# A pipelined two-layer convolution block on one core: the output's second term scaled by ScalarE and added by DMA, and the work between turns placed elsewhere

## The diff under test

- p + scale * q was one VectorE instruction a unit (`p_plus_q`). Now q alone is loaded, ScalarE scales it in place (`scale_q`), and a DMA that adds, issued by GpSimd, brings p onto it (`add_p`). The transpose back and the copy out come one unit later; q has four buffers in place of two.
- ScalarE writes one tile from h (`offset`) where it wrote two (`offset_and_x1`); the constant that differs is added by `scale_q`.
- SyncE issues the loads of the next unit before it waits for the stores of p and q. The first rows of h for a turn are loaded at the end of the turn before.
- The pairs of the first chunks move from GpSimd to VectorE, between the steps of the statistics (`first_pairs`, `second_pairs`), the further row sums stay on GpSimd but run before the turn begins (`first_sums`).
- The per-partition range and the first part of the statistics (copy of the Gram matrix, variance) move into the last unit of a turn.

```diff
                 sp.wait_ge(tail_done, unit + 1)
                 apart()
-                sp.dma_start(q_dram[unit], ut[:, hf, :]).then_inc(pq_stored[hf], 16)
-                sp.wait_ge(x1_summed[hf], 16 * (n + 1))
+                sp.dma_start(q_dram[unit], logs[:, hf, 3, :]).then_inc(pq_stored[hf], 16)
+                sp.wait_ge(p_summed[hf], 16 * (n + 1))
                 apart()
-                sp.dma_start(p_dram[unit], x1t[:, hf, :]).then_inc(pq_stored[hf], 16)
...
-                u, ud = 2 * nC + hf, 2 * nd + hf
-                began = first and k == 0
+                nb, nd = n - 16, n - 48
+                ud = 2 * nd + hf
                 if A:
                     sp.wait_ge(xa_used, 2 * n + hf + 1)
                     apart()
@@ -266,14 +272,16 @@
                     apart()
                     sp.dma_start(xb[:, hf, :, :], x_sub[2 * nb + hf]).then_inc(xb_loaded[hf], 16)
                 if Ds:
-                    if began and hf == 0:
-                        for p in pq_stored:
-                            sp.wait_ge(p, 32 * CHUNKS * (s - 2))
-                            apart()
-                    sp.wait_ge(o_filled, 2 * ud)
+
+                    sp.wait_ge(o_filled, 2 * ud + 2)
                     apart()
-                    sp.dma_start(pd[:, hf, :], p_dram[ud]).then_inc(pq_loaded[hf], 16)
-                    sp.dma_start(qd[:, hf, :], q_dram[ud]).then_inc(pq_loaded[hf], 16)
+                    sp.dma_start(qd[:, 2 * k + hf, :], q_dram[ud]).then_inc(q_loaded[2 * k + hf], 16)
+
+            def half_chunk(s, i, k, hf, A, Bs, Cs, Ds, first, last):
+                n = 16 * s + 2 * i + k
+                nb, nC, nd = n - 16, n - 32, n - 48
+                u = 2 * nC + hf
+                began = first and k == 0
...
-                if Ds and hf == 0 and not began:
+                if Ds and hf == 1 and not began:
+
                     sp.wait_ge(o_copied, 4 * nd + 1)
                     apart()
                     sp.dma_start(out_chunk[nd - 1], o_sb[:, 1 - k, :, :]).then_inc(o_stored[1 - k], 16)
+
+                if hf == 0:
+                    loads(s, i, k, 1, A, Bs, Ds)
+                elif k == 0:
+                    loads(s, i, 1, 0, A, Bs, Ds)
+                elif not last:
+                    loads(s, i + 1, 0, 0, A, Bs, Ds)
                 if Cs and not began:
                     store_pq(u - 2, nC - 1, hf)
 
             def turn(s, A, Bs, Cs, Ds):
-                if Cs:
-                    for p in h_stored:
-                        sp.wait_ge(p, 16 * PAIRS * (s - 1))
+                if (A or Bs):
+                    loads(s, 0, 0, 0, A, Bs, False)
+                if Ds:
+                    for hf in range(2):
+                        store_pq(32 * (s - 2) - 2 + hf, 16 * (s - 2) - 1, hf)
+                    for p in pq_stored:
+                        sp.wait_ge(p, 32 * CHUNKS * (s - 2))
                         apart()
-                    first = 16 * (s - 2)
-                    if some(64 * (s - 2)):
-                        sp.wait_ge(odd_filled, 64 * (s - 2))
-                    apart()
-                    for m in range(2):
-                        for hf in range(2):
-                            load_rows(first + m, 1 - m, hf)
+                    loads(s, 0, 0, 0, False, False, True)
...
                     apart()
                     sp.dma_start(h_dram[n - 17], h_out[:, 1, :, :].rearrange("p r c -> p (r c)")
                                  ).then_inc(h_stored[1], 16)
+
+                    for p in h_stored:
+                        sp.wait_ge(p, 16 * PAIRS * s)
+                        apart()
+                    if Cs:
+                        sp.wait_ge(odd_filled, 64 * (s - 1))
+                        apart()
+                    for hf in range(2):
+                        for m in range(2):
+                            load_rows(n - 32 + m, 1 - m, hf)
                 if Ds:
...
-            def first_pairs(m, hf, load):
-
...
+            def add_p(unit, at):
+
+                pool.wait_ge(q_scaled, unit + 1)
+                apart()
+                g.dma_start(qd[:, at, :], p_dram[unit], accum_op=ALU.add).then_inc(sum_ready[at], 16)
+
+            def sum_p(unit, hf):
 
                 pool.wait_ge(tail_done, unit + 1)
                 apart()
-                g.dma_start(x1t[:, hf, :], logs[:, hf, 4, :], accum_op=ALU.add).then_inc(x1_summed[hf], 16)
+                g.dma_start(ut[:, hf, :], logs[:, hf, 4, :], accum_op=ALU.add).then_inc(p_summed[hf], 16)
+
+            def first_sums(image, hf, behind):
+
+                if hf == 0:
+                    if behind:
+
+                        pool.wait_ge(log_ready[3], 32 * image)
+                        apart()
+                    g.memset(t2[:, :, ROWS - 2:ROWS, :], 0.0).then_inc(pool_done, own.one())
+                    g.memset(t4[:, :, ROWS - 4:ROWS, :], 0.0).then_inc(pool_done, own.one())
+                for m in range(2):
+                    if m == 1:
+
+                        pool.wait_ge(t_ready[8], 34 * image + 2 * hf + 1)
+                        apart()
+                    more_row_sums(1 - m, hf, 34 * image + 2 * hf + m + 1, 34 * image + 2 * m + hf + 1)
 
             def turn(s, A, Bs, Cs, Ds):
...
+                            u = 32 * image + 4 * i + 2 * k + hf
+                            begin = first and k == 0 and hf == 0
+                            if Cs and not begin and not (last and k == 1 and hf == 1):
+                                half_chunk(i, k, hf)
+                            if Ds:
+                                add_p(u - 32, 2 * k + hf)
+                            if Cs and not begin and not (last and k == 1 and hf == 1):
+                                sum_p(u - 1, 1 - hf)
+                pair(0, True, False)
+                with own.loop(1, PAIRS - 1, POOL_PAIR if Cs else 0) as i:
+                    pair(i, False, False)
+                pair(PAIRS - 1, False, True)
                 if Bs:
                     pool.wait_ge(range_in, s)
                     apart()
                     g.partition_all_reduce(rr[:, 2:4], rr[:, 0:2], 128, RMAX).then_inc(range_out, 1)
                 if Cs:
-                    sum_x1(32 * (s - 1) - 1, 1)
+                    sum_p(32 * (s - 1) - 2, 0)
+                if Bs:
+                    first_sums(s - 1, 0, Cs)
+                if Cs:
+                    sum_p(32 * (s - 1) - 1, 1)
+                if Bs:
+                    first_sums(s - 1, 1, False)
 
             images(lambda lo, hi: own.loop(lo, hi, POOL_IMAGE), turn)
...
-            def turn_back(unit, hf, d):
+            def turn_back(unit, i, at, d):
+
                 if d == 0:
-                    pe.wait_ge(sum_ready, unit + 1)
+                    pe.wait_ge(sum_ready[at], 16 * (i + 1))
                 pe.wait_ge(o_copied, 2 * unit + d + 1)
                 for r in range(4):
-                    ins = t.transpose(o_ps[:, r * CH:(r + 1) * CH], pd[:, hf, (4 * d + r) * W:(4 * d + r + 1) * W],
+                    ins = t.transpose(o_ps[:, r * CH:(r + 1) * CH], qd[:, at, (4 * d + r) * W:(4 * d + r + 1) * W],
                                       ident[:, :])
                 ins.then_inc(o_filled, 1)
...
-                if Ds:
-                    turn_back(2 * nd + hf, hf, 0)
+                if Ds and not first:
+                    turn_back(2 * nd + hf - 1, *behind(8 * (s - 3) + i, k, hf), 0)
                 if A:
                     gram_rows(n, hf, 1)
                 if Bs:
                     mix_x(nb, 2 * hf + 1)
-                if Ds:
-                    turn_back(2 * nd + hf, hf, 1)
+                if Ds and not first:
...
-            def offset_and_x1(unit, n, hf):
+            def offset(unit, n, hf):
 
                 act.wait_ge(odd_filled, 2 * unit + 2)
                 if some(32 * n):
                     act.wait_ge(pq_stored[hf], 32 * n)
-                a.activation(ut[:, hf, :], odd[:, :], ACT.Identity, bias=col[:, NEGMIN:NEGMIN + 1]).then_inc(ut_ready, 1)
-                a.activation(x1t[:, hf, :], odd[:, :], ACT.Identity, bias=col[:, XK + hf:XK + hf + 1],
-                             scale=col[:, XS + hf:XS + hf + 1]).then_inc(x1_ready, 1)
-
-            def square_contrasts(unit, hf, steps):
+                a.activation(ut[:, hf, :], odd[:, :], ACT.Identity, bias=col[:, XK + hf:XK + hf + 1],
+                             scale=col[:, XS + hf:XS + hf + 1]).then_inc(ut_ready, 1)
+
+            def scale_q(i, k, hf):
+
+                at = 2 * k + hf
+                act.wait_ge(q_loaded[at], 16 * (i + 1))
+                a.activation(qd[:, at, :], qd[:, at, :], ACT.Identity, bias=col[:, KD + hf:KD + hf + 1],
+                             scale=col[:, NE + hf:NE + hf + 1]).then_inc(q_scaled, 1)
+
...
                 tail = Cs and not first
+                if Ds:
+                    scale_q(8 * (s - 3) + i, k, hf)
                 if tail:
```

(176 more changed lines are left out.)

34 lines of the change are left out of this document (15 added, 19 removed).

## The computation

```python
x = x + _L0_conv_ref(_gn(x), gamma0)      # softmax(x^T x) mixes the channels
x = x + _L1_conv_ref(_gn(x), w1, b1, w2, b2, gamma, beta, moving_mean, moving_var)

def _L1_conv_ref(x, w1, b1, w2, b2, gamma, beta, moving_mean, moving_var):
    x = (x - xmin) / (xmax - xmin + EPS)                       # range of the whole image
    measures = stack([_box_sum(x, k) for k in (2, 4, 8, 16)])
    log_m = log(measures + EPS)
    alphas = einsum('bhwcs,s->bhwc', log_m, lr_c) / sum(lr_c ** 2)
    excite = sigmoid(relu(alphas.mean(axis=(1, 2)) @ w1 + b1) @ w2 + b2)
    # sim: cosine of log_m and its fitted line, over the scales
    alpha_norm = (alphas - moving_mean) / sqrt(moving_var + BN_EPS) * gamma + beta
    return sim * sigmoid(alpha_norm) + (1.0 - sim) * x * excite[:, None, None, :]
```

## Baseline

| what | value |
| --- | --- |
| median of three runs | 6612.71 us (6608.85 to 6625.27) |
| the profiled execution | 6632.39 us; span 6630.7 us; mean granted clock of TensorE 0.909 |
| busy, share of the span | TensorE 76%, weight loads 70%, VectorE 82%, ScalarE 72%, GpSimd 27% |
| DMA | 1344.72 MB, mean 203 GB/s |
| the chain of waits that ended last | TensorE 31%, ScalarE 18%, DMA 17%, issue 16%, VectorE 14%, GpSimd 3% |
| its largest lines | box sums (L530) 12%, x load for work A 7%, accumulating DMA into x1t 6% |
| the range is taken (turn ends) | first of 8 at 416.6 us, last at 5690.3 us |
| one unit in the steady part | two successive accumulating DMAs on the chain start at 2500.54 and 2542.31 us, two units apart: 20.9 us |
| one gap between turns | last `gated` on VectorE before the range at 2665.56 us, the first box sum on the chain at 2749.59 us |

### Profiler output for the unedited kernel

One profiled execution on the slowest core, in us unless ns is written; L12 is line 12 of the kernel. 1 busy time (PEld: TensorE's weight loads), 2 busy tenths in 40 slices (PEclk: granted clock), 3 DMA queues, 4 the chain that ended last, 5 costly groups with the idle time before them and its releaser, 6 DMA issues.

```text
span 6630.7 us, 108223 instructions
## 1 busy us (share of the span) xinstructions
PE 5047.4 (76%) x35320; PEld 4635.9 (70%) x35320; DVE 5429.1 (82%) x6453; ACT 4779.8 (72%) x5203; POOL 1760.3 (27%) x1201
## 2 busy tenths in 40 slices
PE   6968887688858888588867888588876877466643
PEld 5757776688848888578857888588866777466642
DVE  1349998699968999699987999699997999599961
ACT  0118887588858888488866888488876888588851
POOL 0022222422233222322214222322214222333310
PEclk9989999899979999799989999799988999788865
DMA  3635554577756777477756777477765666455556
GB/s 115 196 123 169 177 176 150 163 241 245 246 166 204 248 248 241 134 250 249 248 181 195 249 251 242 134 240 251 247 196 176 220 222 223 131 187 180 183 184 228
DMA packets 874519, 1344.72 MB, mean 203 GB/s; under 512 B 38704, under 2 KB 694096, under 8 KB 857936
## 3 DMA queue, kind: packets, MB, share of 16 engines
q1 hardware_dynamic: 837456, 1208.16, 53.2%
q0 software_dynamic: 36864, 134.23, 10.7%
HBM read 671.16 MB, written 536.87 MB: 182 GB/s over the span
## 4 chain that ended last, share of the span: by engine, by line
PE 31%; ACT 18%; DMA 17%; issue 16%; DVE 14%; POOL 3%; SPq 1%; DVEq 0%; ACTq 0%; POOLq 0%
PE even L530 12%; DMA xa<-in_x_dram 7%; DMA x1t<-logs 6%; PE h_ps L511 5%; PE g_ps L488 4%; ACT logs L706 3%; PE odd L530 2%; PE even L532 2%; ACT logs L735 2%; DMA hr<-h_scratch 2%; DVE ut L1013 2%; DMA qd<-q_scratch 2%; PE g_ps L489 2%; ACT logs L722 2%; ACT odd L706 2%
## 5 line engine op out<-in xcount | busy, mean ns | idle before, releaser
L530 PE MATMUL even<-band,t 128*128 128x128 f32 x12288 | 1891.2, 286 | 470.5 <-ACT logs L706 313.2
L530 PEld LDWEIGHTS even<-band,t 128*128 128x128 f32 x12288 | 1660.9, 201 | 525.0 <-issue 448.9
L387 POOL TENSOR_TENSOR t<-t 128x1024 f32<-128x1024 f32 (+3 forms) x800 | 1339.6, 1686 | 1157.6 <-DVE logs L997 1114.6
L706 ACT ACTIVATE logs<-even,col 128x1024 f32<-128x1024 f32 x512 | 571.0, 1115 | 945.5 <-PE even L530 944.8
L511 PE MATMUL h_ps<-mix,xt 128*128 128x256 f32 x4096 | 994.2, 386 | 183.3 <-ACT xt L693 182.6
L428 POOL DMA_DIRECT2D x1t<-logs x256 | 226.4, 884 | 2933.4 <-DVE ut L1013 2863.6
L511 PEld LDWEIGHTS h_ps<-mix,xt 128*128 128x128 f32 x4096 | 737.5, 190 | 313.6 <-ACT xt L693 233.3
L488 PE MATMUL g_ps<-xa 128*128 128x257 f32 x2048 | 652.5, 401 | 259.5 <-DMA xa<-in_x_dram 259.4
L532 PE MATMUL even<-band,t 128*128 128x128 f32 x4096 | 791.9, 275 | 0.0
L892 DVE CUSTOM_DVE_ANT_0 h_out<-h_ps,shift,mx 128x512 f32<-128x512 f32 x512 | 382.9, 748 | 361.3 <-PE h_ps L511 356.7
L532 PEld LDWEIGHTS even<-band,t 128*128 128x128 f32 x4096 | 621.9, 192 | 0.0
(11 more groups left out here) (184 smaller groups left out, 10311.4 us busy)
## 6 DMA issues: line engine op xcount, KB each, us to landing
xa<-in_x_dram SPq DMA_DIRECT2D x256, 512.0 KB, 4.6
xb<-in_x_dram SPq DMA_DIRECT2D x256, 512.0 KB, 5.5
h_scratch<-h_out SPq DMA_DIRECT2D x128, 1024.0 KB, 7.0
hr<-h_scratch SPq DMA_DIRECT2D x256, 512.0 KB, 6.4
q_scratch<-ut SPq DMA_DIRECT2D x256, 512.0 KB, 2.7
x1t<-logs POOLq DMA_DIRECT2D x256, 512.0 KB, 5.1
p_scratch<-x1t SPq DMA_DIRECT2D x256, 512.0 KB, 3.1
pd<-p_scratch SPq DMA_DIRECT2D x256, 512.0 KB, 6.0
```

The source lines that it names most:

```text
L387: ins = g.tensor_tensor(dst[:, hf, d:d + n, :], src[:, hf, d:d + n, :], src[:, hf, e:e + n, :], ALU.add)
L530: ins = t.matmul(o, src[:, hf, at, :], band[:, which, :], start=True, stop=(which < 3))
L706: a.activation(dst, src[:, :], ACT.Ln, bias=col[:, EPSR:EPSR + 1]).then_inc(log_ready[which], 1)
```

## Forecast, written ahead of the run

The prediction took VectorE to set the pace inside turns, with TensorE standing still between them. Turn starts 249, units 213 and last turn 50 us summed to 512 us, giving 6100 us, range 5960 to 6330.

## On the chip

Faster: a run takes 3.4% less time than it did.

The changed kernel takes 6395.80 us (6393.4 to 6398.0) against 6618.86 us (medians of four runs each): a ratio of 0.9664, interval 0.9647 to 0.9681. It is faster by 223 us, not by the 512 us that were forecast, and the time lies above the range.

The account below looks back on a forecast made before the run.

Parts of the forecast that it names:

- the sum for the turn starts: Between turns: removing 217.5 us of waits for GpSimd's row sums and 72 us for x, less 41 us on VectorE, nets 249 us.
- The last turn: Last turn, 280 us for about 32 units with two buffers: four buffers should give some 50 us.
- Units: Inside the turns: 0.95 of VectorE's 1.29 us for p + q gained in each of 224 units, 213 us.
- The sentence on the loads: Inside the turns: x loads no longer stand behind a store that waits for the accumulating DMA; no separate size given.
- the one on VectorE: Inside the turns: VectorE loses p + q, 1.29 us a unit.
- VectorE sets the pace: Inside a turn VectorE sets the pace, busy 447.1 of 460 us in the steady stretch of a full turn.
- That ScalarE's load stays: Inside the turns: ScalarE trades x1 for the scaling, so its load is unchanged.
- 224 units: The units that had both works, each expected to gain 0.95 us, 213 us in all.
- The first x load: At turn starts: the load that waited behind the p and q stores is hoisted, about 9 us at each of eight, 72 us.
- The added cost: In each gap VectorE gains four pair operations of at most 1.29 us, 41 us.
- The way to the other side: Added accumulations in one software queue fill the DMA: 224 units lose 2.8 us each, 627 us, near 6730 us; slower 0.06.

## Review

### Why the prediction was wrong

The direction held, the sum didn't: 512 us were forecast, 239 us stand between the two profiled executions (223 us by the medians). The main cause of the gain is two things: the x loads issued ahead of the stores (142 us when made alone in the kernel before), and the box sums of a turn that no longer wait for GpSimd's row sums at its start (the seven gaps between turns 2 to 9 became 119 us shorter). The step that failed most is the sum for the turn starts: 249 us were forecast and 122 came. The last turn, forecast to gain 50 us, lost 32, and the units gained about 150 us of 213. A unit is one of the 32 steps of a turn, its period the time from one to the next, and a gap the way from the last unit of a turn to the first of the next; all four works run in turns 3 to 7, the full turns.

- *Units: 0.95 of the 1.29 us that VectorE's p + q took were to be gained in each of 224 units, 213 us, put down first to VectorE losing p + q.* The sentence on the loads was right, the one on VectorE wrong. With only the x loads moved the periods fell from 20.77 to 19.41 us in turn 2 and from 21.13 to 20.42 us in turns 3 to 7; the whole change has 19.36 and 20.39. An instruction of the same size given back to VectorE in the changed kernel cost 0.1 us a unit (20.47 to 20.54 us). The trace of before could have told the two apart. Its chain in a full turn, start and us:

```profile
3008.73 5.47 DMA x1t<-logs
...
3015.01 5.53 DMA xa<-in_x_dram
...
3022.17 1.80 PE even L530 x16
```

  The x load came on the chain right after the accumulating transfer, because SyncE's one order put it behind a store that waits for that transfer. And turn 2, which never had p + q on VectorE, ran at 20.77 us, hardly better than the full turns at 21.13 us: VectorE was not what held it.

- *"VectorE sets the pace", so relief there becomes time.* VectorE was busy 97%, and with the loads moved 99%, so it was a limit, at 20.4 us. A second one stood at the same place. The chain of the changed kernel in a full turn, start and us:

```profile
2702.62 1.23 ACT qd L739
2703.85 0.18 ACT ut L732
...
2704.84 1.12 ACT logs L725
...
2706.09 2.04 PE even L545 x16
...
2710.11 1.05 ACT logs L750
2711.16 0.98 ACT odd L725
...
2722.53 1.79 PE even L545 x16
```

  ScalarE's scaling of q (line 739) comes first in a unit, and the logarithm (line 725) that the next box sum waits for comes behind it. That ScalarE's load stays was true (18.5 us a unit in turn 4, before and after), but the place of an instruction in a ring that two engines take turns in matters, not only the load. Without the scaling the full turns took 19.78 us. What holds them there, above the 19.36 us of turn 2, was not tried.

- *224 units.* These are the units of turns 3 to 9. Turns 8 and 9 are 64 of them; they have no x loads for work A, and turn 9 none at all. They gained nothing (8 us lost together). In turn 9 the change to the unit was mainly p + q off VectorE and the scaling onto ScalarE, and it went from 19.92 to 19.96 us. Why turn 8 became 0.2 us slower is open; without the scaling it took 19.87 us. It is luck that the total came nearer: 44 of the 150 us came in turn 2, which the forecast left out.

- *Turn starts: 249 us, 31 us at each of eight.* The waits to be removed were counted too high, and the cost added on VectorE too low. The forecast added 150.8 us that TensorE's matmuls and 66.7 us that its weight loads waited for GpSimd. The two are the same time: the two waits of the weight loads are those of the last two starts, where the matmuls wait as well. The trace of before, in the third gap (from `quadratic`, an instruction of VectorE in each unit, in the turn's last one) and at the last start; line 488 of TensorE works on x, line 530 makes the box sums:

```profile
2662.03 1.22 DVE L970 TENSOR_TENSOR logs<-logs 128x1024 f32<-128x1024 f32 x1
2714.01 0.29 DVE L1305 COPY shift<-shift 128x256 f32<-128x256 f32 x1
2724.07 1.23 PE L488 MATMUL g_ps<-xa 128*128 128x257 f32 x2 [9.00 <-DMA xa<-in_x_dram]
2744.43 3.78 PE L530 MATMUL even<-band,t 128*128 128x128 f32 x16 [17.42 <-POOL t L412]
...
5750.51 1.78 PEld L530 LDWEIGHTS even<-band,t 128*128 128x128 f32 x8 [37.60 <-POOL t L412]
5750.51 1.86 PE L530 MATMUL even<-band,t 128*128 128x128 f32 x7 [37.52 <-POOL t L412]
```

  So 150.8 us in seven gaps could go, and none at the start of turn 2, where no such wait stands; up to the first unit of that turn 3 us were gained. The first x load was put at 9 us at each of eight starts, 72 us; TensorE waited for it in five gaps, 40 us in all. Nor did issuing it early pay: with the loads put back behind the stores the seven gaps summed to 583.2 us, with them early to 584.3.

  The added cost was put at four instructions, 41 us. In six of the gaps the statistics run, and there their last instruction on VectorE (`shift`) ends 8 to 13 us later than before, 68 us in all, although the range was taken 6 us earlier. Of the waits, 150.8 + 40 = 191 us, these 68 leave about 122; measured were 119. The same gap of the changed kernel:

```profile
2535.03 1.22 DVE L1017 TENSOR_TENSOR logs<-logs 128x1024 f32<-128x1024 f32 x1
2599.76 0.29 DVE L1381 COPY shift<-shift 128x256 f32<-128x256 f32 x1
2601.06 1.06 PE L503 MATMUL g_ps<-xa 128*128 128x257 f32 x2
2603.25 1.95 PE L545 MATMUL even<-band,t 128*128 128x128 f32 x16
```

  TensorE no longer waits for x or for GpSimd, but the statistics end 65.0 us behind `quadratic` in place of 52.3. The forecast left out what GpSimd's sums, now beside the statistics, do to VectorE's other instructions. With those sums cut short the statistics end at 48.0 us and the seven gaps are 14 us shorter each. The Trainium skill says in "SBUF — State Buffer", section "Who interferes with whom", that a VectorE instruction with two SBUF inputs and a GpSimd instruction that reads SBUF contend, and that the second to issue fully blocks. The trace agrees: a two-element sum that takes 0.15 us with GpSimd's sums cut short took 2.30 us, begun at 2551.97 us, 0.4 us after an add of GpSimd, and ended with it (2554.27 and 2554.25 us).

- *Last turn: 50 us gained by four buffers.* It lost 32 us, counted from the last unit of turn 9. The 280 us that the forecast divided by 32 units also held the end of turn 9 and the drain; copy outs spanned 205.1 us, 6.4 us a unit. And the buffers were not the limit: a round of scale, adding transfer, transposes and copies was. Its chain in the changed kernel, start and us:

```profile
6180.10 9.54 DMA qd<-p_scratch
...
6189.79 1.12 PE o_ps L563 x4
...
6193.23 1.24 ACT qd L739
...
6195.16 9.64 DMA qd<-p_scratch
```

  Two units take 15.1 us. ScalarE's order puts the scaling of a unit behind the copy of an earlier one, so the adding transfer can't start before. The copy outs spanned 229.2 us; with a plain transfer in its place 213.9 us, with no scaling 196.1 us.

- *The way to the other side, that the added accumulations hold up the full turns,* didn't come: with p loaded without adding their period stayed at 20.39 us.

### What to carry to other kernels

In a queue issued in one order, look first for a load behind a store that waits: moving it cost no engine anything and was worth 142 us here. Before taking work from a busy engine, look at a stretch that already runs without that work; if it isn't faster, something else sets the pace. Before adding two rows of waits, look when they happen: two that end at the same moment are one. When GpSimd work is moved beside a chain on VectorE, count what the chain's own instructions lose, not only what was added.

### What the runs showed of the hardware

- GpSimd's zeroing, which only writes, also held up a VectorE instruction: 2.39 us for two elements with one tensor input, until the zeroing had ended (2544.53 and 2544.51 us). It took 0.24 us with the zeroing cut short; GpSimd issued a DMA just before in both runs.
- An adding transfer of 512 KB cost more than a plain one by the same queue: 23.1% of 6391 us against 17.5% of 6373 us, for 256 transfers that differ, is 1.4 us of all 16 DMA engines each.
